# The second edge stage of a two-layer graph network gathers x1 and normalises the gathered rows itself

## The edit

The tensor h2 and the node pass that wrote it are gone. The relation layer gathers rows of x1 into one of four sets of buffers (two before). VectorE takes mean and variance of each gathered row, ScalarE takes the root of variance plus epsilon, VectorE its reciprocal and the shift, and ScalarE normalises the rows in place. GpSimd gathers four batches ahead, VectorE's body of batch b takes the moments of batch b+3 and the scale of b+2, ScalarE's normalises b+2. The first eight loads of x1 for the last pass are issued before the relation layer ends. All loops over batches step by four.

```diff
-    h2 = nc.dram_tensor("h2", (ROWS, D), F32, kind="Internal").ap()
...
-        hg = sb("hg", [P, 2 * J, D])
+        hg = sb("hg", [P, SETS * J, D])
+        eps_col = sb("eps_col", [P, 1])
+        deviation = sb("deviation", [P, 2 * J])
...
-            def second_body(n, u):
-                h_u = (u + 3) % 4
-                free, normal = counts(sp, NT * (n - 7), NT * (n - 4))
-                if exists(n, NN):
-                    if is_past(n, 8):
-                        sp.wait_ge(second.h, free)
-                    sp.dma_start(n_x[u], node_rows(x1, n)).then_inc(second.loaded[u], 16)
-                if exists(n - 5, NN):
-                    sp.wait_ge(second.h, normal)
-                    sp.dma_start(node_rows(h2, n - 5), n_h[h_u]).then_inc(second.h_out[h_u], 16)
-
-
-            sp.wait_ge(added, 16 * J * NB)
-            for n in range(8):
-                second_body(n, n)
-            with sp.Fori(8, NN - 7, 8) as n:
-                for u in range(8):
-                    second_body(n + u, u)
-            for n in range(NN, NN + 5):
-                second_body(n, n % 8)
...
+            sp.wait_ge(added, 16 * J * NB)
+            for n in range(8):
+                sp.dma_start(n_x[n], node_rows(x1, n)).then_inc(third.loaded[n], 16)
...
-            node_scales(second)
-
-
-            def gather2(b, u, j):
+            def gather2(b, q, j):
                 nc.gpsimd.indirect_dma_start(
-                    hg[:, J * u + j, :], None, h2,
-                    bass.IndirectOffsetOnAxis(ap=g_idx[:, J * u + j:J * u + j + 1], axis=0)
-                ).then_inc(gathered2[u], 16)
-
-            def gather2_may_start(b, u):
-                now, before = counts(pool, b + 1, b - 1)
+                    hg[:, J * q + j, :], None, x1,
+                    bass.IndirectOffsetOnAxis(ap=g_idx[:, J * q + j:J * q + j + 1], axis=0)
+                ).then_inc(gathered2[q], 16)
+
+            def gather2_may_start(b):
+                now, before = counts(pool, b + 1, b - SETS + 1)
                 pool.wait_ge(const_pool, CONSTS)
                 pool.wait_ge(g2idx, now)
-                if is_past(b, 2):
+                if is_past(b, SETS):
...
+            def body2(b, q):
+                u = q % 2
+                if exists(b + SETS):
+                    gather2_may_start(b + SETS)
+                    gather2(b + SETS, q, 0)
+                    gather2(b + SETS, q, 1)
                 pool.wait_ge(sum2, b + 1)
                 pool.wait_ge(sidx2, b + 1)
                 scatter2(b, u, 0)
                 scatter2(b, u, 1)
-                if exists(b + 3):
-                    gather2(b + 3, 1 - u, 2)
-                    gather2(b + 3, 1 - u, 3)
+                if exists(b + SETS):
+                    gather2(b + SETS, q, 2)
+                    gather2(b + SETS, q, 3)
                 scatter2(b, u, 2)
                 scatter2(b, u, 3)
 
             pool.wait_ge(sums_set, 16 * 2 * NB)
-            for u in range(4):
-                pool.wait_ge(second.h_out[u], 16 * (NN // 4))
-            for b in range(3):
-                gather2_may_start(b, b % 2)
+            pool.wait_ge(added, 16 * J * NB)
+            for b in range(SETS):
+                gather2_may_start(b)
                 for j in range(J):
-                    gather2(b, b % 2, j)
-            with pool.Fori(0, NB - 5, 2) as b:
-                for u in range(2):
-                    body2(b + u, u)
-            for b in range(NB - 4, NB):
-                body2(b, b % 2)
+                    gather2(b, b % SETS, j)
+            for b in range(SETS):
+                body2(b, b)
+            with pool.Fori(SETS, NB - 9, SETS) as b:
+                for q in range(SETS):
+                    body2(b + q, q)
+            for b in range(NB - 6, NB):
+                body2(b, b % SETS)
...
-            node_pass(second)
-
-
-            def gather2_rows(b, u):
-                if is_past(b, 2):
-                    dve.wait_ge(gathered2[u], 16 * J * (b // 2) if isinstance(b, int) else b * 32 - 32 * u)
-                nc.vector.tensor_copy(g_idx[:, J * u:J * (u + 1)],
+            def gather2_rows(b, q):
+                if is_past(b, SETS):
+                    dve.wait_ge(gathered2[q], 16 * J * (b // SETS) if isinstance(b, int) else b * 16 - 16 * q)
+                nc.vector.tensor_copy(g_idx[:, J * q:J * (q + 1)],
                                       gather_idx[:, bass.ds(b, 1), 0:J].rearrange("p b j -> p (b j)")
                                       ).then_inc(g2idx, 1)
+
+            def row_moments(b, q, v):
+                arrived, biased = counts(dve, b * 16 + 64 - 16 * q, b - 1)
+                dve.wait_ge(const_pool, CONSTS)
+                dve.wait_ge(gathered2[q], arrived)
+                if is_past(b, 2):
+                    dve.wait_ge(row_bias, biased)
+                for j in range(J):
+                    nc.vector.bn_stats(stats[:, J * v + j, :], hg[:, J * q + j, :]).then_inc(row_stats, 1)
+                here, = counts(dve, J * (b + 1))
+                dve.wait_ge(const_pool, CONSTS)
+                dve.wait_ge(row_stats, here)
+                for j in range(J):
+                    nc.vector.bn_aggr(mv[:, J * v + j, :], stats[:, J * v + j, :]).then_inc(row_mv, 1)
+
+            def row_affine(b, v):
+                before, = counts(dve, b - 1)
+                dve.wait_ge(row_dev, b + 1)
+                if is_past(b, 2):
+                    dve.wait_ge(rows_normal, before)
+                part = slice(J * v, J * (v + 1))
+                nc.vector.reciprocal(rstd[:, part], deviation[:, part]).then_inc(row_scale, 1)
+                dve.wait_ge(row_scale, b + 1)
+                nc.vector.scalar_tensor_tensor(nbias[:, part], mv[:, part, 0], -1.0, rstd[:, part],
+                                               ALU.mult, ALU.mult).then_inc(row_bias, 1)
...
+            def rel_body(b, q):
+                u = q % 2
                 if exists(b):
                     rel_mask(b, u, 0)
                 if exists(b - 1):
                     rel_add_up(b - 1, 1 - u, 3)
+                if exists(b + 2):
+                    row_affine(b + 2, u)
                 if exists(b + 1):
                     rel_stage(b + 1, 1 - u)
                 if exists(b):
                     rel_add_up(b, u, 0)
                     rel_mask(b, u, 2)
-                if exists(b + 3):
-                    gather2_rows(b + 3, 1 - u)
+                if exists(b + SETS):
+                    gather2_rows(b + SETS, q)
                 if exists(b):
                     rel_add_up(b, u, 1)
                     rel_scatter_rows(b, u)
                     rel_add_up(b, u, 2)
+                if exists(b + 3):
+                    row_moments(b + 3, (q + 3) % SETS, 1 - u)
                 if exists(b + 1):
                     rel_repeats(b + 1, 1 - u)
 
-            gather2_rows(0, 0)
-            gather2_rows(1, 1)
-            gather2_rows(2, 0)
+            dve.wait_ge(gathered_s, 16 * J * NB)
+            dve.wait_ge(gathered_d, 16 * J * NB)
+            for b in range(SETS):
...
+            def row_deviation(b, v):
+                act.wait_ge(row_mv, J * (b + 1))
+                part = slice(J * v, J * (v + 1))
+                nc.scalar.activation(deviation[:, part], mv[:, part, 1], ACT.Sqrt, bias=eps_col[:]
+                                     ).then_inc(row_dev, 1)
+
+            def row_normalise(b, q, v):
+                act.wait_ge(row_bias, b + 1)
+                for j in range(J):
+                    last = nc.scalar.activation(hg[:, J * q + j, :], hg[:, J * q + j, :], ACT.Relu,
+                                                scale=rstd[:, J * v + j:J * v + j + 1],
+                                                bias=nbias[:, J * v + j:J * v + j + 1])
+                last.then_inc(rows_normal, 1)
 
             def rel_turned(b, u):
                 act.wait_ge(rT_psum, b + 1)
@@ -1202,25 +1233,37 @@
                                                 scale=hot[u][:, j, q:q + 1])
                 last.then_inc((masked_even_b, masked_odd)[j % 2], 1)
 
-            def rel_body(b, u):
+            def rel_body(b, q):
+                u = q % 2
                 if exists(b):
-                    for j in range(3):
-                        rel_mask(b, u, j)
+                    rel_mask(b, u, 0)
+                    rel_mask(b, u, 1)
+                if exists(b + 2):
+                    row_normalise(b + 2, (q + 2) % SETS, u)
+                if exists(b):
+                    rel_mask(b, u, 2)
                 if exists(b + 1):
                     rel_turned(b + 1, 1 - u)
                 if exists(b - 1):
                     rel_sums(b - 1, 1 - u)
                 if exists(b):
                     rel_mask(b, u, 3)
-
+                if exists(b + 3):
+                    row_deviation(b + 3, 1 - u)
+
+            row_deviation(0, 0)
+            row_deviation(1, 1)
+            row_normalise(0, 0, 0)
```

(76 more changed lines are left out.)

## What the kernel has to compute

```python
def _layernorm(x, eps=1e-05):
    m = jnp.mean(x, axis=-1, keepdims=True)
    v = jnp.var(x, axis=-1, keepdims=True)
    return (x - m) / jnp.sqrt(v + eps)

h = jnp.maximum(_layernorm(x), 0.0)
x = x + attention_layer(h, src, dst, edge_type_3, ...)   # x1 in the kernel
h = jnp.maximum(_layernorm(x), 0.0)
hr = jnp.einsum('nd,rdo->rno', h, weight)                # 8 relations
msg = hr[edge_type_8, src]
agg = segment_sum(msg, dst)
x = x + relu(agg + h @ self_loop_weight + bias)
```

## Where the time went without the edit

| what | before |
|---|---|
| time, median of 3 | 4050.49 us (4050.01 to 4053.79) |
| span of the profiled execution | 4048.1 us |
| node pass 2300 to 2400, VectorE / ScalarE / GpSimd busy | 88.2 / 97.3 / 55.0 of 100 us |
| relation layer 2500 to 3600, VectorE / ScalarE / GpSimd / TensorE busy | 806 / 703 / 891 / 837 of 1100 us |
| granted TensorE clock in 2300 to 2400, 2500 to 3600, 3720 to 4048 | 0.50, 0.97, 0.77 of full speed |
| mean busy share of the DMA engines in the same three | 0.93, 0.32, 0.89 |
| one batch of the relation layer | 12.85 us (the same scatter starts at 2904.38 and 2917.23) |

### Its profile

The page is one execution under the profiler, slowest core; times in us unless marked ns, Lnnn a source line. Parts: engine busy times, 40 slices in busy tenths (PEclk is TensorE's granted clock), DMA queues, the critical chain, the costliest instruction groups (busy, mean ns, idle before and its releaser), DMA issues.

```text
span 4048.1 us, 114464 instructions
## 1 busy us (share of the span) xinstructions
PE 2865.1 (71%) x40968; PEld 2064.9 (51%) x40968; DVE 2700.0 (67%) x6578; ACT 2672.5 (66%) x6035; POOL 2842.5 (70%) x2198
## 2 busy tenths in 40 slices
PE   0068888888888888888888305777777777775666
PEld 0056766666767766777777202333333333332655
DVE  6656666665666666666666486777777777776887
ACT  6856666666666666666666496666666666665765
POOL 3456776676676776777776356888888888887776
PEclk9999999999999999999999557999999999998787
DMA  9924444444444444444444593333333333333898
GB/s 357 405 70 90 90 90 89 90 85 89 88 89 89 90 90 89 90 89 86 90 89 88 135 342 97 41 41 41 41 41 41 41 41 41 41 41 71 323 346 309
DMA packets 455449, 464.95 MB, mean 115 GB/s; under 512 B 68474, under 2 KB 372159, under 8 KB 455412
## 3 DMA queue, kind: packets, MB, share of 16 engines
q1 hardware_dynamic: 301610, 333.94, 25.5%
q0 software_dynamic: 150528, 128.58, 22.5%
q10 hardware_dynamic: 3274, 2.02, 0.2%
HBM read 207.44 MB, written 205.43 MB: 102 GB/s over the span
## 4 chain that ended last, share of the span: by engine, by line
issue 29%; DMA 25%; POOL 24%; ACT 6%; PE 4%; DVE 4%; POOLq 1%; SPq 1%; ACTq 0%; DVEq 0%
DMA x<-summed,s_idx 16%; POOL hg L514 8%; POOL hg L578 5%; POOL x L537 5%; POOL agg_odd L595 4%; DMA hg<-h,g_idx 3%; DMA agg<-summed_b,s_idx_b 2%; POOL agg L595 2%; DMA k_blk<-x 2%; DMA a_blk<-x 1%; ACT summed L1080 1%; DVE stats L678 1%; PE psum L1458 1%; DMA agg<-summed,s_idx 1%; ACT a_turned L1057 1%
## 5 line engine op out<-in xcount | busy, mean ns | idle before, releaser
L514 POOL DMA_INDIRECT hg<-h,g_idx x784 | 794.4, 1013 | 256.7 <-issue 230.0
L537 POOL DMA_INDIRECT x<-summed,s_idx x392 | 630.0, 1607 | 394.7 <-DMA x<-summed,s_idx 291.3
L578 POOL DMA_INDIRECT hg<-h,g_idx x392 | 392.1, 1000 | 130.3 <-issue 98.8
L1447 PE MATMUL psum<-w_rel,hTs 128*128 128x512 f32 x784 | 406.0, 643 | 98.6 <-DVE own_sc L959 89.4
L492 POOL TENSOR_TENSOR rstd<-var_e,minus_half 128x7 f32<-128x7 f32 x168 | 249.6, 1485 | 269.0 <-DVE var_e L685 182.9
L1447 PE MATMUL psum<-w_rel,hTd 128*128 128x512 f32 x784 | 383.8, 613 | 71.6 <-DVE own_sc L959 59.5
L1110 ACT COPY a_blk<-a_turned 32x1024 f32<-32x1024 f32 x392 | 409.0, 1043 | 12.3 <-DVE a_turned L826 2.8
L1123 ACT COPY k_blk<-psum 32x1024 f32<-32x1024 f32 x392 | 393.2, 1003 | 31.0 <-PE psum L1283 18.4
L1283 PE MATMUL psum<-hTd,wv 128*32 128x128 f32 x6272 | 251.7, 327 | 168.0 <-DVE q_tok L811 167.2
L1283 PEld LDWEIGHTS psum<-hTd,wv 128*32 128x32 f32 x6272 | 214.4, 132 | 189.6 <-DVE q_tok L811 184.3
L1447 PEld LDWEIGHTS psum<-w_rel,hTs 128*128 128x128 f32 x784 | 139.0, 197 | 280.5 <-DVE own_sc L959 129.2
(11 more groups left out here) (194 smaller groups left out, 8197.6 us busy)
## 6 DMA issues: line engine op xcount, KB each, us to landing
m_dense<-m_strip SPq DMA_DIRECT2D x1568, 32.0 KB
agg<-b_self SPq DMA_DIRECT2D x98, 256.0 KB
agg_odd<-zeros SPq DMA_DIRECT2D x98, 256.0 KB
k_blk<-x SPq DMA_DIRECT2D x56, 448.0 KB, 4.9
a_blk<-x SPq DMA_DIRECT2D x56, 448.0 KB, 5.0
hg<-h,g_idx POOLq DMA_INDIRECT x1176, 2.6
k_blk<-in_x SPq DMA_DIRECT2D x28, 448.0 KB, 8.0
x<-k_blk SPq DMA_DIRECT2D x28, 448.0 KB, 8.8
```

Source lines behind the costliest of these rows:

```text
L514: nc.gpsimd.indirect_dma_start(hg[:, s, :], None, h1, bass.IndirectOffsetOnAxis(ap=g_idx[:, s:s + 1], axis=0)).then_inc(gathered_s if s < ...
L537: nc.gpsimd.indirect_dma_start(x1, bass.IndirectOffsetOnAxis(ap=s_idx[:, j:j + 1], axis=0), summed[:, j, :], None, compute_op=ALU.add).the ...
L578: nc.gpsimd.indirect_dma_start(hg[:, J * u + j, :], None, h2, bass.IndirectOffsetOnAxis(ap=g_idx[:, J * u + j:J * u + j + 1], axis=0)).the ...
L1447: last = nc.tensor.matmul(y[:, 512 * a:512 * (a + 1)], r_T[u][:, P * j:P * (j + 1)], w_rel[:, 4 * a:4 * (a + 1), :].rearrange("p r o -> p ...
```

## Timing with the edit

Slower: a run takes 13.7% more time than it did.

The changed kernel takes 4601.69 us (median, 4598.05 to 4610.76) against 4052.14 us (median, 4050.01 to 4054.67) for the kernel before, measured again beside it. The ratio is 1.137 (95% interval 1.135 to 1.139): 549.6 us slower. The profiled execution spans 4596.2 us.

What follows compares the result with a forecast made beforehand. The prediction took a closed loop of VectorE, GpSimd and ScalarE to bound each edge-stage batch at 18.65 us, 5.8 more than today. Its sum was 4050 - 160 + 545 = 4435 us, range 4330 to 4570.

Steps and rivals of the forecast that it cites:

- the closed loop between the engines: Second edge stage: VectorE, GpSimd and ScalarE wait in a circle once per batch; 18.65 us taken, +545 us over some 94 batches.
- What the change removes: Node pass before the second edge stage: its removal takes 162 us off the path.
- a few us: Last pass: eight tiles loaded early gain it a few us more.
- that start-up: Start of the second edge stage: about 5 us added before the first product.
- The net of the three: Node pass gone, early loads and the wait before the first product together: -160 us.
- By busy time the new work fits: Second edge stage: added VectorE work (about 1.8 us a batch) and ScalarE work fit into GpSimd's 12.85 us a batch.
- The step that failed: Loop from VectorE's last reduction through ScalarE's sums to the scatters: sums end after perhaps 3.6 us, 4.55 today.
- when the products are ready early: Second edge stage: condition for ScalarE's sums ending perhaps 3.6 us after VectorE's last reduction.
- at a lower clock the loop grows by about another microsecond: Second edge stage: TensorE idles more, and a lower clock adds about a microsecond to the 17.6 to 18.6 us loop.
- The other terms: Rest of the loop: two scatters 3.8 us, gather 1.3, landing 2.6 after issue, statistics 1.4, comparisons to next reduction 4.9.
- The rival named in the prediction: Second edge stage: gathers run further ahead, GpSimd stays the limit at 12.85 us a batch, 3885 us; chance of faster 0.08.

## Review

### Why the prediction was right in its cause and wrong in its size

The prediction was 4435 us (4330 to 4570). Measured were 4601.69 us, outside the range. The direction and the closed loop between the engines held; the length of one turn of it was set too short, and one wait in it was misread.

- **What the change removes was right.** The prediction took 162 us for the node pass between the edge stages; the two traces show the first gather of the relation layer at 2457.12 us before and at 2295.63 us after, 161.5 us earlier. The last pass gained 10.7 us by early loads (forecast "a few us"). The first scatter comes 42.0 us after the first gather where it came after 29.3; that start-up was put at about 5 us and cost 12.7. The net of the three, forecast as -160 us, is -159.5 us, so close because the two small misses happen to cancel.

- **By busy time the new work fits; that was right.** With every added instruction kept, but moments, scale and normalisation each moved one batch nearer to their use, the batch took 12.84 us, as before the change, and the kernel 3877.04 us against 4035.76 us for the kernel before on that chip.

- **The main cause is a new closed loop in the program order; that was right.** VectorE takes the moments of batch b+3 in its body of b. The last two gathers of b+3 are issued behind two scatters of b-1. Those wait for ScalarE's sums of b-1, and these for work at the start of VectorE's same body. Once per batch VectorE and GpSimd wait for each other, 8.09 and 7.65 us in one batch read from the trace, and a batch takes 20.42 us instead of 12.86. That is 720.3 us more in the relation layer, and the gains of 161.5 and 10.7 us go under in it. Three runs show it. The same work one batch nearer removed the loss (ratio to the kernel before 0.9605). Moving only the last two gathers ahead of the scatters removed most of it (0.9789). Leaving out the whole normalisation but keeping the wait left most of it (1.0951).

- **The step that failed is the length of that loop, between VectorE's last reduction and GpSimd's scatter.** The prediction gave 3.6 us from the end of that reduction to the end of ScalarE's sums, "when the products are ready early", said of the whole loop that "at a lower clock the loop grows by about another microsecond", and put nothing between the sums and the scatter. Its own terms made 18.6 to 19.6 us and it took 18.65, the low end; 20.42 were measured. The missing 1.77 us over 94 batches are 166 us, and the time missed by 167. In one turn of the changed kernel the stretch to the end of the sums took 5.67 us (2901.81 to 2907.48) and the hand-over to the scatter 0.91 us more (to 2908.39).

- **The products were not ready early.** The prediction has the sums wait for VectorE's last reduction. In the trace TensorE takes in program order the third relation product of the batch, the turn of the next rows and then the sums, and that product waits for VectorE's mask just ahead of the last reduction. It starts at 2900.83; the reduction ends at 2901.81; TensorE's sums start only at 2905.26. So the third product lies in the loop, and its length counts.

- **The clock cost more than was allowed.** TensorE stands idle for 8.27 us ahead of that product, the granted clock of the stage falls from 0.97 to 0.75 (a mean between its levels of 1.2 and 2.4 GHz), and the product takes 3.78 us where it took 1.98. With ten extra products a batch in that gap the granted clock was 1.00, the product 1.98 us, the batch 18.70 us and the ratio 1.105 instead of 1.137. So the idle time of TensorE costs 1.7 us a batch, where "about another microsecond" had been allowed. The section "HAM oscillation — how this bites in real kernels" of the page "TensorE: Matmul & The Clock Gate" of the Trainium skill tells of the same behaviour, a wait between groups of products after which each group starts at the lower clock; the trace agrees, with 3.78 us in all 86 batches counted.

- **Two smaller terms.** At full clock the stretch to the end of the sums still took 4.01 us and not 3.6, as ScalarE's new normalisation (1.65 us) stands ahead of the sums. The hand-over from the end of ScalarE's sums to the start of the scatter was left out: it took 0.9 us in each of the 88 batches that run inside the program's loop, in the changed kernel and with ten extra products alike. In batches written out before and behind that loop it took 0.27 or 0.28 us (the sums of the first batch end at 2337.33, its scatter starts at 2337.60), so the 0.9 us go with the loop and are no fixed price of waking GpSimd; what takes them there stays open. In the kernel before, GpSimd did not wait for sums inside the loop, and only the 0.30 us between two of its instructions were to be seen there. Together: 0.7 us for the clock, 0.4 for the stretch at full clock and 0.9 for the hand-over, less 0.3 by which the terms below were shorter than forecast, are the missing 1.7 to 1.8 us.

- **The other terms held.** Two scatters 3.8 us (2908.39 to 2912.21), one gather 1.3, landing 2.6 us after the issue, moments 1.3 us (2916.13 to 2917.40, forecast 1.4), comparisons to next reduction 4.7 (2917.40 to 2922.13, forecast 4.9). The gather instruction itself shows 0.98 us, while VectorE's statistics began 2.60 us after its start. In the page "Perfetto Trace Analysis" of the Trainium skill, section "Per-instruction lifecycle: what the profiler-reported window actually captures", the reported end of such an instruction is that of writing its descriptors, not of moving the data; the trace agrees, with 0.98 against 2.60 us, so the loop has to be summed with landings and not with the widths on GpSimd's track.

- **The rival named in the prediction**, gathers far enough ahead of the statistics and GpSimd still the limit at 3885 us, did not happen here, but it is what the kernel does once the statistics stand one batch nearer to their use: 3877.04 us.

The share of the clock was thus shown by a run; those of the hand-over and of ScalarE's work were read from traces, and no run took either away by itself.

### What to carry to other kernels

When an engine that runs in order is given a new wait, write down which instruction of which iteration it waits for, and follow that back through every engine until it reaches the waiting engine again. If one turn advances one iteration, its length is the least time of an iteration, whatever the busy shares say. Here four buffers in flight were enough, but the work on them was started one iteration too early, ahead of instructions that its own input depended on. On each engine look for the instruction that stands just ahead in program order and ends last, not only for the one whose result is needed. Price such a loop with what waiting brings along: landings rather than issue widths, the hand-over to an engine that had to wait, and TensorE at the clock it has after the idle time that the loop itself creates.

### What the runs showed of the hardware

- With six extra products a batch, gaps of mostly 3 to 4.7 us stood before the third product, and it took anything from 1.98 to 3.78 us (3.41 or 3.18, for example); the gaps of the changed kernel (8.3 us in the median) always gave 3.78 us, and those of the run with ten extra products (0.7 us) always 1.98.
- Work that is thrown away made a kernel faster: ten useless products a batch took the ratio from 1.137 to 1.105, with the granted clock at 1.00 instead of 0.75 and nothing else changed.
- Inside the program's loop GpSimd started a scatter 0.9 us after the end of the ScalarE copy that it waited for, three times the 0.30 us it leaves between two DMAs that need not wait; in batches written out outside the loop the same hand-over took 0.27 or 0.28 us.
